# First five and last four rounds of a software pipeline written out in an order of their own, one-time work made into steps

### Which function is being tuned?

```python
h = _layernorm(x) * (1 + ca) + sa
x = x + ga * mamba(h)     # W_in, causal conv of 4 taps, silu, scan over chunks, y*silu(z), rms norm, W_out
h = _layernorm(x) * (1 + cb) + sb
x = x + gb * moe(h)       # softmax gate, weights under 0.1 dropped and the rest rescaled,
                          # sum over the 8 experts of weight * (h @ expert_w[e] + expert_b[e])
```

### What does the change do?

One-time work of the prologue becomes steps (`w_first`, `w_second`, `modulation`, `selection`, `gate_rows`, `bias_masks`, `bias_parts`, `bias_tile`, `wo_first`, `wo_second`, `e_second`, `gates_first`), and the waits that stood alone between the steps move into the steps that need them. On every engine the prologue and the iterations n = 0 to 16 are replaced by a list of their own, and so are the last four iterations; the loop runs from n = 20 to NTILE - 4 (for the DMA engine from 16) in the order it had. Tiles, shapes and arithmetic are the same. GpSimd, new prologue and the beginning of its list:

```diff
+            def e_second(pool, i):
+                k, cols = i // 2, slice(i % 2 * EC // 2, (i % 2 + 1) * EC // 2)
+                pool.wait_ge(ACT0.sem, ACT0.at[f"ehi{i}"])
+                pool.tensor_tensor(e_lo[:, k, cols], stage_e[k][:, cols], e_hi[:, k, cols].bitcast(F32), ALU.subtract).then_inc(POOL0.sem, 1)
+
+            do(halo, pool, 0)
             do(n_ve, pool, 0)
             do(n_rstd, pool, 0)
             do(n_lo, pool, 0)
-            do(halo, pool, 0)
             do(n_lo, pool, 2)
-            for k in range(KT):
-                for i in range(2):
-                    cols = slice(i * EC // 2, (i + 1) * EC // 2)
-                    pool.wait_ge(ACT0.sem, ACT0.at[f"ehi{2 * k + i}"])
-                    pool.tensor_tensor(e_lo[:, k, cols], stage_e[k][:, cols], e_hi[:, k, cols].bitcast(F32),
-                                       ALU.subtract).then_inc(POOL0.sem, 1)
-            pool.wait_ge(s_late, 16 * len(late))
-            pool.wait_ge(ACT0.sem, ACT0.at["g0"])
-
-            for n in range(0, NTILE + 16, T):
+            e_second(pool, 0)
+            do(scd_, pool, 0)
+            e_second(pool, 1)
+            e_second(pool, 2)
+            e_second(pool, 3)
+            do(halo, pool, 4)
+            do(n_ve, pool, 4)
+            do(n_rstd, pool, 4)
+            do(xs_, pool, 0)
+            do(xd_, pool, 0)
+            do(n_lo, pool, 4)
+            do(y2_, pool, 0)
+            do(xd_, pool, 1)
+            do(n_lo, pool, 6)
+            do(y2_, pool, 1)
+            do(xs_, pool, 1)
+            do(scd_, pool, 1)
+            do(xd_, pool, 2)
+            do(xs_, pool, 2)
+            do(n_ve, pool, 8)
+            do(y2_, pool, 2)
+            do(scd_, pool, 2)
+            do(rs_, pool, 0)
...
```

ScalarE:

```diff
             do(n_h, act, 0)
             mixe(act, -3)
             do(n_h, act, 2)
             mixe(act, -2)
-            act.wait_ge(s_vec, 16 * n_vec)
+            bias_loads(act, 0)
             do(exp_u, act, 0)
-            do(ln_w, act, 0)
+            e_first(act, 0)
             do(ca0, act, 0)
-            act.wait_ge(POOL0.sem, POOL0.at["bz"])
-            bias_loads(act, 0)
             do(ca1, act, 0)
             bias_loads(act, 1)
+            do(ln_w, act, 0)
+            bias_loads(act, 2)
             do(ln_dt, act, 0)
             do(ca2, act, 0)
-            bias_loads(act, 2)
+            bias_loads(act, 3)
             do(csT_rows, act, 0)
+            do(ca3, act, 0)
+            do(ca4, act, 0)
             do(decays, act, 0)
-            do(ca3, act, 0)
-            bias_loads(act, 3)
+            e_first(act, 1)
+            e_first(act, 2)
+            bias_loads(act, 4)
+            do(ca5, act, 0)
             do(si0, act, 0)
-            do(ca4, act, 0)
-            bias_loads(act, 4)
             do(si1, act, 0)
-            do(ca5, act, 0)
+            e_first(act, 3)
+            do(gzs, act, 0)
+            wo_first(act, 0)
+            wo_first(act, 1)
+            wo_first(act, 2)
+            wo_first(act, 3)
+            do(si2, act, 0)
             bias_loads(act, 5)
-            e_first(act, 0)
-            do(si2, act, 0)
-            e_first(act, 1)
-            do(gzs, act, 0)
-            e_first(act, 2)
             do(gzs, act, 2)
-            e_first(act, 3)
-            loaded(act, s_wo)
-            act.wait_ge(s_late, 16 * len(late))
-            for k in range(XT):
-                act.activation(wo_hi[:, k], stage_wo[:, k], ACT.Copy, scale=nw[:, k:k + 1]).then_inc(ACT0.sem, 1)
-            act.wait_ge(PE0.sem, PE0.at["g0"])
-            act.activation(gates[:, 0].rearrange("p a n -> p (a n)"), py[:, 0], ACT.Copy).then_inc(ACT0.sem, 1)
-
-            for n in range(0, NTILE + 16, T):
+            do(La, act, 0)
+            do(Lb, act, 0)
+            gates_first(act)
+            do(Lxa, act, 0)
+            do(Lxb, act, 0)
...
```

VectorE, the new list up to the first tile of the scan (the steps' bodies are those of the old prologue; the lines taken out are shown under it):

```diff
+            do(n_st, dve, 0)
+            do(n_st, dve, 1)
+            do(n_ag, dve, 0)
+            do(n_st, dve, 2)
+            do(n_st, dve, 3)
+            do(n_ag, dve, 1)
+            do(n_ag, dve, 2)
+            do(n_ag, dve, 3)
+            do(n_xn, dve, 0)
+            do(n_xn, dve, 1)
+            do(n_xn, dve, 2)
+            modulation(dve, 0)
+            modulation(dve, 1)
+            selection(dve)
+            do(n_xn, dve, 3)
+            w_first(dve, "f")
             do(n_hi, dve, 0)
+            mixr(dve, -3)
+            w_second(dve, "f")
             do(n_hi, dve, 2)
             mixr(dve, -2)
             do(nabs_, dve, 0)
+            do(n_st, dve, 4)
+            w_first(dve, "z")
             do(w1_, dve, 0)
+            do(n_ag, dve, 4)
+            w_second(dve, "z")
             do(tA0, dve, 0)
             do(tB0, dve, 0)
             do(tC0, dve, 0)
             do(tA1, dve, 0)
+            do(dts_, dve, 0)
             do(tB1, dve, 0)
             do(tC1, dve, 0)
             do(tA2, dve, 0)
             do(tB2, dve, 0)
             do(tC2, dve, 0)
+            do(n_st, dve, 5)
             do(cse_, dve, 0)
+            do(n_st, dve, 6)
             do(es_, dve, 0)
+            modulation(dve, 2)
             do(tA3, dve, 0)
+            modulation(dve, 3)
             do(tB3, dve, 0)
             do(tC3, dve, 0)
             do(tA4, dve, 0)
             do(tB4, dve, 0)
             do(tC4, dve, 0)
             do(tA5, dve, 0)
+            gate_rows(dve)
             do(tB5, dve, 0)
+            do(n_ag, dve, 5)
             do(tC5, dve, 0)
+            bias_masks(dve)
+            bias_parts(dve)
+            do(n_st, dve, 7)
+            bias_tile(dve, 0)
+            bias_tile(dve, 1)
+            bias_tile(dve, 2)
+            do(n_ag, dve, 6)
+            bias_tile(dve, 3)
+            wo_second(dve, 0)
+            wo_second(dve, 1)
+            do(n_ag, dve, 7)
+            wo_second(dve, 2)
+            wo_second(dve, 3)
+            do(gs_, dve, 0)
+            do(n_xn, dve, 4)
+            do(n_xn, dve, 5)
+            do(n_xn, dve, 6)
+            do(M_, dve, 0)
+            do(n_hi, dve, 4)
+            do(n_xn, dve, 7)
+            do_mix(mixr, dve, -2)
+            do(y1_, dve, 0)
+            do(S_, dve, 0)
+            do(y3_, dve, 0)
+            do(y4_, dve, 0)
...
-            for t in range(T):
-                do(n_st, dve, t)
-            for t in range(T):
-                do(n_ag, dve, t)
-            for t in range(T):
-                do(n_xn, dve, t)
...
-            dve.wait_ge(PE0.sem, PE0.at["mod23"])
-            modulation(dve, (2, 3))
...
-            for n in range(0, NTILE + 16, T):
```

TensorE, and the end of its last list:

```diff
+            def gate_rows(pe):
+                loaded(pe, s_mod)
+                for j, m in enumerate((2, 5)):
+                    for k in range(KT):
+                        last = mm_(px[0:NB, 0, j * DM:(j + 1) * DM], scT[:, k], stage_m[k][:, m * DM:(m + 1) * DM], k == 0, k == KT - 1)
+                last.then_inc(PE0.sem, 1)
+
+            def modulation_late(pe):
+                loaded(pe, s_mod)
+                pe.wait_ge(DVE0.sem, DVE0.at["m11"])
+                modulation(pe, ((2, 3), (3, 4)))
+
+            def gates_first(pe):
+                pe.wait_ge(DVE0.sem, DVE0.at["grow"])
+                pe.wait_ge(S["n_h"], 2)
+                mm_(py[:, 0], ident[0:NB, 0:1].to_broadcast([NB, P]), grow, True, True).then_inc(PE0.sem, 1)
+
             modulation(pe, ((0, 0), (1, 1)))
             do(hT_, pe, 0)
             do(hT_, pe, 2)
+            gate_rows(pe)
             mix(pe, -3)
             mix2(pe, -3)
             mix(pe, -2)
             mix2(pe, -2)
+            modulation_late(pe)
             do(ft0, pe, 0)
             do(ft1, pe, 0)
             do(ft2, pe, 0)
-            loaded(pe, s_mod)
-            for j, m in enumerate((2, 5)):
-                for k in range(KT):
-                    last = mm_(px[0:NB, 0, j * DM:(j + 1) * DM], scT[:, k], stage_m[k][:, m * DM:(m + 1) * DM], k == 0, k == KT - 1)
-            last.then_inc(PE0.sem, 1)
+            do(gt_, pe, 0)
             do(cs_, pe, 0)
             do(ft3, pe, 0)
-            pe.wait_ge(DVE0.sem, DVE0.at["m11"])
-            modulation(pe, ((2, 3), (3, 4)))
             do(ft4, pe, 0)
             do(ft5, pe, 0)
             do(z_, pe, 0)
+            gates_first(pe)
             do(z_, pe, 2)
-            pe.wait_ge(DVE0.sem, DVE0.at["grow"])
-            pe.wait_ge(S["n_h"], 2)
-            mm_(py[:, 0], ident[0:NB, 0:1].to_broadcast([NB, P]), grow, True, True).then_inc(PE0.sem, 1)
-
-            for n in range(0, NTILE + 16, T):
+            do(xT_, pe, 0)
+            do(G_, pe, 0)
+            do(hT_, pe, 4)
+            do(yoff_, pe, 0)
+            do_mix(mix, pe, -2)
+            do_mix(mix2, pe, -2)
+            do(ydiag_, pe, 0)
+            do(hT_, pe, 6)
+            do(state_, pe, 0)
+            do(xT_, pe, 1)
+            do(G_, pe, 1)
+            do(yoff_, pe, 1)
+            do(ydiag_, pe, 1)
+            do(ft0, pe, 4)
...
+            do(wout_, pe, NTILE - 1)
```

(231 more changed lines are left out.)

1216 lines of the change are left out of this document (1178 added, 38 removed).

### What did one profiled run look like?

The page is one execution under the profiler, slowest core; times in us unless marked ns, Lnnn a source line. Parts: engine busy times, 40 slices in busy tenths (PEclk is TensorE's granted clock), DMA queues, the critical chain, the costliest instruction groups (busy, mean ns, idle before and its releaser), DMA issues. The chain is left out here.

```text
span 2127.2 us, 49779 instructions
## 1 busy us (share of the span) xinstructions
PE 2059.9 (97%) x15714; PEld 1757.7 (83%) x15714; DVE 1765.5 (83%) x3813; ACT 1798.6 (85%) x4276; POOL 1639.4 (77%) x1753
## 2 busy tenths in 40 slices
PE   5789999999999999999999999999999999999996
PEld 4578888888888888888888888888888888888875
DVE  7688888888888888888888888888888888888863
ACT  5589888889888889988889988889988889989872
POOL 3558877778877778877778877788878788787786
PEclk9799999999999999999999999999999999999998
DMA  4222222312222312222312222322222222222210
GB/s 142 76 65 84 81 62 78 91 59 85 83 74 64 91 59 86 91 66 64 91 60 86 89 67 63 91 76 73 86 66 65 89 83 67 86 75 68 68 55 21
DMA packets 152196, 160.94 MB, mean 76 GB/s; under 512 B 15128, under 2 KB 134528, under 8 KB 151936
## 3 DMA queue, kind: packets, MB, share of 16 engines
q1 hardware_dynamic: 150160, 157.63, 24.3%
q10 hardware_dynamic: 1776, 0.12, 0.1%
HBM read 139.88 MB, written 17.83 MB: 74 GB/s over the span
## 5 line engine op out<-in xcount | busy, mean ns | idle before, releaser
L946 DVE SCALAR_TENSOR_TENSOR feat<-pa,cw,feat 128x512 f32<-128x512 f32 x567 | 423.9, 748 | 62.5 <-ACT feat L631 53.1
L1319 PE MATMUL pe<-e_hi,h_hi 128*128 128x512 f32 x1024 | 462.1, 451 | 4.7 <-DVE eacc L1128 1.9
L1319 PE MATMUL pe<-e_hi,h_lo 128*128 128x512 f32 x1024 | 404.5, 395 | 0.0
L1319 PE MATMUL pe<-e_lo,h_hi 128*128 128x512 f32 x1024 | 404.3, 395 | 0.0
L1319 PE MATMUL pa<-h_hi,w_hi 128*128 128x260 f32 x1260 | 371.3, 295 | 4.3 <-DVE feat L946 3.9
L693 ACT ACTIVATE lm<-lm,e3in 128x128 f32<-128x128 f32 x1024 | 322.3, 391 | 49.8 <-DMA lm<-cs_rows 49.8
L1319 PE MATMUL pa<-h_lo,w_hi 128*128 128x260 f32 x1260 | 357.0, 283 | 0.0
L1319 PE MATMUL pa<-h_hi,w_lo 128*128 128x260 f32 x1260 | 356.2, 283 | 0.0
L703 ACT ACTIVATE lm<-lm,lndt 128x128 f32<-128x128 f32 x1024 | 326.0, 393 | 0.8
L492 POOL TENSOR_TENSOR ex<-ex 128x512 f32<-128x512 f32 x128 | 165.3, 1291 | 182.1 <-ACT ex L776 182.1
L1128 DVE SCALAR_TENSOR_TENSOR eacc<-pe,wg,eacc 128x256 f32<-128x256 f32 x512 | 244.0, 477 | 34.3 <-PE pe L1319 22.6
(11 more groups left out here) (187 smaller groups left out, 5445.0 us busy)
## 6 DMA issues: line engine op xcount, KB each, us to landing
lm<-cs_rows SPq DMA_DIRECT2D x128, 512.0 KB, 4.5
ebc<-cs_rows SPq DMA_DIRECT2D x256, 128.0 KB, 4.0
xin<-_attn_hidden_states_dram SPq DMA_DIRECT2D x32, 512.0 KB, 4.1
xres<-_attn_hidden_states_dram SPq DMA_DIRECT2D x128, 128.0 KB, 3.4
out_dram<-x SPq DMA_DIRECT2D x128, 128.0 KB, 3.1
gz<-in_L_wmod_dram SPq DMA_DIRECT2D x2, 512.0 KB, 8.7
ex<-in_L_ffn_expert_w_dram SPq DMA_DIRECT2D x1, 1024.0 KB, 10.8
x<-in_L_ffn_expert_w_dram SPq DMA_DIRECT2D x1, 1024.0 KB, 13.1
```

The lines of the kernel that those rows point to most:

```text
L946: dve.scalar_tensor_tensor(out=acc, in0=proj_bank(x, i)[:, :, 1 + j:1 + j + HT], scalar=cw[:, f, j:j + 1], in1=acc, op0=ALU.mult, op1=ALU. ...
L1319: return pe.matmul(o, lhsT=l, rhs=r, start=start, stop=stop, skip_group_check=True)
```

### How long did it take before?

| | |
|---|---|
| time, median of 3 runs | 2131.55 us (2129.22 to 2132.04) |
| the profiled execution | 2128.89 us, span 2127.2 us |
| TensorE matmul busy | 2059.9 us, 97% |
| TensorE weight load busy | 1757.7 us, 83% |
| ScalarE busy | 1798.6 us, 85% |
| VectorE busy | 1765.5 us, 83% |
| GpSimd busy | 1639.4 us, 77% |
| instructions | 49779 |
| DMA | 160.94 MB, mean 76 GB/s |

### Faster or slower?

Run time stayed within half a per cent, down by 0.43%.

| | before | after |
|---|---|---|
| median | 2131.16 us (2129.22 to 2133.56, 6 runs) | 2122.16 us (2119.35 to 2124.12, 6 runs) |
| span of the profiled execution | 2127.2 us | 2119.5 us |
| ratio to before | | 0.9957, 95% interval 0.9947 to 0.9967 |

The kernel is 0.43% faster, 9.0 us by the medians. I had forecast 19 us.

What follows compares the result with a forecast made beforehand. TensorE was taken to bound the long middle, so only the two ends could gain: 2131.5 - 14 (head) - 5 (end) = 2112.5 us, range 2098 to 2127; faster by over 0.2% was given 0.86.

Steps and rivals of the forecast that it cites:

- the head: Start of the kernel, TensorE's idle time and lowered clock from 40 to 140 us: new order forecast to save 14 us.
- The middle: From 140 to 2040 us, TensorE busy 1895.5 of 1900 us, order unchanged: nothing expected from it.
- The end: Last 37.2 us, TensorE idle 12.1 us at a granted clock of 0.83: together 5 us less.
- e2 as the last expert matmuls: At the end, GpSimd's two additions of ex would run beside the last matmuls: 2.0 us.
- tighter interleaving: At the end, the rest of the forecast gain beyond e2 last: may give 3 us more.
- e3: Expert matmuls on TensorE, last before the change; GpSimd's additions of ex, 1.27 and 0.73 us, came after them.
- about a third of the 30 idle us and some of the clock: TensorE idle 17.0 us from 40 to 75 us and 13.3 in the next 65, plus lowered clock: 14 us less.
- the two waits that the forecast read: In the head, GpSimd waits 20.7 us for ScalarE's first e_hi, TensorE 11.4 us for group 1's normalised xin.
- takes group 1's statistics, the e_lo pieces and the gate rows earlier: Head moves that, with TensorE starting tile 0 before group 1's transposes, were to bring the 14 us.
- one of the many new ones waits on a late producer, such as VectorE's one-time work: Slower side: TensorE's strict order stalls, waits repeat through the first four groups, about 2138 us; slower 0.07.
- VectorE's one-time bias work ahead of the scan: In the head, VectorE still does bias parts and bias tiles before gs of tile 0, limiting the gain; no separate size.

### Why was the prediction wrong?

The direction was right, faster by more than 0.2%; the size was half of the forecast, 9.0 us by the medians in place of 18.6 (2122.16 us, forecast 2112.5, stated range 2098 to 2127). The main cause of the gain is the end of the kernel: with the new lists of the last four iterations alone it took 0.9974 of the time before, 5.5 us less. The main cause of the miss is the head, forecast at 14 us: its new order removes the waits seen in the profile before and puts others, for loads that haven't landed yet, ahead of them. With the steps that make these waits put back, the kernel gained 4.9 us more, about half of what was missing; the other half stays open.

**The middle: right.** The prediction expected nothing from the 1900 us in which TensorE is busy 1895.5 us and the order is the same. It is busy 1895.9 us of them now. The two traces drift apart by 1.7 us between tile 4 and tile 120. Others with the same code there differ from the kernel before by up to 2.7 us in that stretch, in both directions.

**The end: right in size, in part by another cause, and so in part by luck.** 5 us were forecast. The new end alone, on the old head, took the kernel to 0.9974 of the time before, 5.5 us. The forecast put 2.0 us of it on having e2 as the last expert matmuls, beside which GpSimd's two additions run. It is 1.4 us by the trace (from the last matmul to GpSimd's last step 4.1 us, before 5.5), since only the start of them is covered. The larger part, 3 us in the forecast and named only as "tighter interleaving", rests on one thing: e3 of tile 123 and the last state update stand between the sums of the last softmax and the transpose that needs its result. TensorE had waited 3.2 us there and then run at a granted clock of 0.50, matmuls of 0.63 us in place of 0.39, for some 6 us. With those two pieces moved ahead of the sums, the changed kernel lost 6.0 us (TensorE then waited 4.8 us there), and with the last tile's experts in their old order it lost 3.4 us. The two losses add up to more than the 5.5 us, so they are not shares of it.

**The head: the step that failed.** The term of 14 us was too large: the head brought between nothing and 4 us. The forecast took "about a third of the 30 idle us and some of the clock: 14 us". With the new head alone the kernel took 0.9997 of the time before: 0.6 us, and 3.7 us by the difference between the changed kernel and the new end alone. The idle time did fall, from 17.0 to 10.4 us in the stretch from 40 to 75 us, and the two waits that the forecast read, 20.7 and 11.4 us, shrank to 1.9 and 2.0 us. They were replaced by waits earlier on, in a stretch that the forecast did not count:

- TensorE's gate_rows, moved ahead of the first small sums, waits 3.6 us for the load of w_mod, and with modulation_late behind it the first convolution block starts at 25.9 us in place of 18.1.
- VectorE's first statistics of group 1, moved ahead of the z split and all taps (the multiply-adds of the convolution), wait for x of group 1, which lands at 26.9 us. The taps begin at 29.9 us in place of 22.0.

The forecast named both moves, "takes group 1's statistics, the e_lo pieces and the gate rows earlier", and counted them as gains. It did not ask when their data arrive. An engine runs its list in order, so a step moved up is worth something only if its input is there; if not, it stops everything behind it.

That the two moves cost time is shown by taking them apart. TensorE's part put back alone gave no gain (0.9968 of the time before, the changed kernel 0.9957). VectorE's alone gave none (0.9954). Both together gave 4.9 us (0.9934), and further kernels with both and small moves on ScalarE and VectorE took 0.9933, 0.9938 and 0.9927. One with both, and ScalarE's first e_hi piece later, took 0.9953, which is not explained and lies at the edge of the noise. The start of the taps doesn't set the time by itself: in that kernel they begin at 21.4 us, and at 25.4 us in the faster one with both edits only.

The two moves are about half of the miss. With both put back the kernel gains 14.1 us, so its head, by difference to the 5.5 us of the new end alone, gains 8.6 us. That leaves 5 of the 14 us: "about a third of the 30 idle us and some of the clock" was an estimate that no run bears out, and which step holds the rest back is open.

Split the other way: the new order kept among the prologue's steps only, with the old loop, cost 3.0 us against the new end alone, and the new order of the first scan groups on the old prologue gained 4.3 us. So the new head is the sum of a gain and a loss, of some 4 and 3 us with an uncertainty of about 3 us on each, rather than 14 us.

**The forecast's own rivals.** The way to the slower side was that "one of the many new ones waits on a late producer, such as VectorE's one-time work". The mechanism did occur, but with another producer, loads in place of VectorE, and it took back only a part of the gain; its 2138 us did not come. VectorE's one-time bias work ahead of the scan, which the forecast counted as a brake, was no brake where it stood: with it out of the way VectorE waited 4.7 us for TensorE before the first scan step. Behind the first scan tiles, where it was moved to, the kernel took 1.0002 of the time before, 9.6 us more than the changed one.

**What stays open.** The best kernel, without those two waits, with VectorE's gate_rows and ScalarE's La and Lb of tile 0 earlier as well, is 15.6 us under the kernel before; about 10 us of that come from the head, by difference to the new end alone (5.5 us). Between 75 and 140 us TensorE is still idle 13.7 us in the changed kernel (clock 0.89) and 13.7 us in the best one (0.95), as before (13.3, 0.89). None of the kernels told what sets the pace there. Nor was it tried to issue the load of x for group 1 ahead of the weights, which might remove one of the two waits without moving a step back.

### What carries over to other kernels?

Before a step is moved up in an engine's list, look up when its inputs land; a load at the end of a long queue of loads makes a step that looks free the one that stops the engine. Judge a new order by landmarks, the time at which the same step of the same tile starts, and not by idle shares of a fixed stretch. If undoing one suspect changes nothing, undo the second together with it before letting it go: waits that run side by side hide each other.

At the end of a pipeline, keep one independent piece of matmul work for the gap in front of each short serial chain (here a softmax). Here it saved the gap and also the stretch of lower clock behind it.

### What did the runs show of the hardware that was not expected?

VectorE can be held for as long as a GpSimd operation runs, even with a tiny instruction: a step of 32 columns took 2.33 us beside a subtraction on GpSimd of 2.36 us (24.90 to 27.26 us), and 0.18 us in the changed kernel without one beside it:

```profile
32.98 0.18 DVE L1646 SCALAR_TENSOR_TENSOR sp<-mo,lnw 128x32 f32<-128x32 f32 x1
```

The same is seen in the kernel before, where a cast of 32 columns took 2.35 us (VectorE, and below it GpSimd's two pieces together):

```profile
45.31 2.35 DVE L1197 CAST wg<-zero 128x32 fp32r<-128x32 f32 x1
```

```profile
44.81 5.20 POOL L522 TENSOR_TENSOR e_lo<-x,e_hi 128x1024 fp32r<-128x1024 f32 x2
```

In both the VectorE instruction started second. The cast ends with the first piece of the two. It does so in all 16 traces of this study, where it takes from 0.75 to 2.35 us, depending on how late it starts, and always ends 0.03 to 0.04 us behind the GpSimd operation that was running when it began. The Trainium skill, page "SBUF — State Buffer", section "Who interferes with whom", says that the two engines share a pair of ports as an exclusive lock, that a VectorE instruction with two inputs in SBUF contends for it with a GpSimd instruction that reads SBUF, and, of VectorE's two-port modes, that whoever issues first has the pair for the whole instruction. The traces agree: the one that came second ended when the first did, 0.04 us behind it. Not every VectorE instruction is held: the taps of the kernel before, three from 38.02 us on in 2.32 us, ran at their usual 0.75 us beside GpSimd's piece of 38.48 us.

The other one is the spread of the head. Four traces with the same code in the whole head and middle reached out of tile 4, GpSimd's last step of that tile, at 240.8, 242.1, 243.1 and 244.4 us. The load of x for the first group, the first thing that VectorE waits for, ended its wait at 4.2 to 4.4 us in all four. The first taps began within 1.2 us of each other, and y2 of tile 0, a GpSimd step of the first scan, within 3.3 us (68.3, 70.1, 70.8 and 71.6 us), so most of the spread arises between 30 and 70 us. The granted clock from 40 to 75 us was 0.78, 0.77, 0.70 and 0.70 in the same order; whether it is a cause or a consequence, the runs do not show.
